# A mixture of experts beside attention: x gathers that run 16 experts ahead, half of the y gathers moved into the experts, Silu and evacuation on ScalarE

## The edit

The x buffers become a ring of 8 pairs, so that the gathers may run 16 experts ahead. ScalarE computes Silu in one activation and evacuates both experts' y; VectorE does neither, and computes the routing weights of all 16 token tiles in a row at the start of the experts. The rows of a token are sorted by address, thus by expert; the 3 lowest are gathered during the experts (48 gathers, in 3 passes of 16 tiles, into a ring of 8 buffers) and added by VectorE to `extra`. Each pass waits for the stores that it needs, a number that VectorE and TensorE compute from the routing. The batches gather the 3 remaining rows with 6 indirect DMAs, into 3 buffers, and are unrolled where before the middle ones ran in a loop. The last quarter of `y_rows` is filled from x at the start. Cut to its core:

```diff
     SI = shared_down_t.shape[0]
     SC = (SI + P - 1) // P
     SW = [min(P, SI - m * P) for m in range(SC)]
-    LATE = 4
+    EARLY = 3
+    LATE = K - EARLY
+    RING, Y_RING = 8, 8
     GROUPS, GT = 4, NT // 4
-    AHEAD = 6
...
+        xg = [[room(1, 2 * H).rearrange("p (s d) -> p s d", s=2) for _ in range(2)] for _ in range(RING)]
...
+        yg = [room(0, 2 * LATE * H).rearrange("p (s k d) -> p s k d", s=2, k=LATE) for _ in range(3)]
+        used[0] = (32 - Y_RING) * H
+        y_ring = [room(0, H) for _ in range(Y_RING)]
...
+            for v in range(E // 4 * SLOTS // T):
+                sp.dma_start(y_rows[3 * E // 4 * SLOTS + v * T:3 * E // 4 * SLOTS + (v + 1) * T, :], x).then_inc(y_begun, 16)
+
...
+                if isinstance(r, int):
+                    sp.wait_ge(y_begun, 16 * (E // 4 * SLOTS // T))
...
-            def gather_x(e, c, i, n):
-
-                if not isinstance(n, int) or n > 0:
-                    pool.wait_ge(xg_in[c][i], 32 * n)
-                    pool.wait_ge(xg_t_done[c][i], n)
+            def gather_x(e, c, i, m, n):
+
+                if not isinstance(m, int) or m > 0:
+                    pool.wait_ge(xg_in[c][i], 32 * m)
+                    pool.wait_ge(xg_t_done[i], n - RING + 1)
                 if isinstance(e, int):
                     rows = [slot_token[:, h, e:e + 1] for h in range(2)]
                 else:
                     pool.tensor_copy(idx_sb[c][i][:], slot_token[:, :, bass.ds(e, 1)].rearrange("p h o -> p (h o)")).then_inc(idx_ready[c][i], 1)
-                    pool.wait_ge(idx_ready[c][i], n - E // 4 + 1)
+                    pool.wait_ge(idx_ready[c][i], m - E // 2 // RING + 1)
                     rows = [idx_sb[c][i][:, h:h + 1] for h in range(2)]
                 pool.sem_inc(gathers_begun, 1)
...
 
-                def four(j):
+                def ring(j):
+                    for c in range(RING):
+                        for i in range(2):
+                            gather_x(2 * (RING * j + c) + i, c, i, r * (E // 2 // RING) + j, r * (E // 2) + RING * j + c)
+
+                repeat(pool, r, E // 2 // RING, ring)
+
...
+            def early():
+
+                pool.wait_ge(stores_needed_ready, 1)
+                for k in range(EARLY):
+                    needed = pool.value_load(stores_needed[0:1, k:k + 1], min_val=16, max_val=16 * (E // 4))
                     for c in range(2):
-                        for i in range(2):
-                            gather_x(4 * j + 2 * c + i, c, i, r * (E // 4) + j)
-
-                repeat(pool, r, E // 4, four)
-
-            def gather_extra(r):
+                        pool.wait_ge(y_stored[c], needed)
...
+                            pool.wait_ge(y_ring_used, q - Y_RING + 1)
+                            pool.sem_inc(gathers_begun, 1)
+                        pool.indirect_dma_start(y_ring[q % Y_RING], None, y_rows,
+                                                bass.IndirectOffsetOnAxis(ap=y_row[:, t, k:k + 1], axis=0)
+                                                ).then_inc(y_ring_in[q % Y_RING], 16)
...
+            def first(r):
+                experts(r)
+                pool.wait_ge(var2_ready, 1)
+                pool.tensor_scalar(var_eps[:], mean_var2[:, :, 1], EPS, None, ALU.add).then_inc(rstd2_step, 1)
+                pool.tensor_scalar(minus_mean[:], mean_var2[:, :, 0], -1.0, None, ALU.mult).then_inc(rstd2_step, 1)
+                pool.wait_ge(rstd2_step, 2)
+                pool.tensor_tensor(rstd2[:], var_eps[:], minus_half[:], ALU.pow).then_inc(rstd2_step, 1)
+                pool.wait_ge(rstd2_step, 3)
+                pool.tensor_tensor(shift2[:], minus_mean[:], rstd2[:], ALU.mult).then_inc(shift2_ready, 1)
+                early()
...
             pool.wait_ge(rounds_done, 1)
-
-            def two_batches(j):
-                for i in range(2):
-                    pool.wait_ge(yg_in[i], (2 * K - LATE) * 16 * j)
-                    pool.wait_ge(yg_late[i], LATE * 16 * j)
-                    pool.tensor_copy(yi_sb[i][:], y_row[:, bass.ds(2 * (2 * j + i), 2), :]).then_inc(yi_ready[i], 1)
-                    pool.wait_ge(yi_ready[i], j + 1)
-                    if not (isinstance(j, int) and j == 0):
-
-                        pool.wait_ge(routed_step, 2 * K * (2 * j + i - 2) + 2 * K - LATE + 1)
-                    pool.sem_inc(gathers_begun, 1)
-                    for q in range(2 * K):
-                        if q == 2 * K - LATE:
-                            pool.wait_ge(combined[i], j)
-                            pool.sem_inc(gathers_begun, 1)
-                        k, s = q // 2, q % 2
-                        pool.indirect_dma_start(yg[i][:, s, k, :], None, y_rows,
-                                                bass.IndirectOffsetOnAxis(ap=yi_sb[i][:, s, k:k + 1], axis=0)
-                                                ).then_inc(yg_in[i] if q < 2 * K - LATE else yg_late[i], 16)
-
-            two_batches(0)
-            with pool.Fori(1, NB // 2) as j:
-                two_batches(j)
+            for b in range(NB):
+                if b >= 3:
+                    pool.wait_ge(yg_in[b % 3], 2 * LATE * 16 * (b // 3))
+                    pool.wait_ge(combined, b - 2)
+                pool.sem_inc(gathers_begun, 1)
+                for q in range(2 * LATE):
+                    k, s = q // 2, q % 2
+                    pool.indirect_dma_start(yg[b % 3][:, s, k, :], None, y_rows,
+                                            bass.IndirectOffsetOnAxis(ap=y_row[:, 2 * b + s, EARLY + k:EARLY + k + 1], axis=0)
+                                            ).then_inc(yg_in[b % 3], 16)
...
-            def tanh(i, n):
+            def hidden(i, n):
                 act.wait_ge(up_done[i], n + 1)
-                act.wait_ge(hid_ready[i], n)
-                act.activation(th[i][:], bank[2 + i][:, 0:(i + 1) * SLOTS], ACT.Tanh, scale=0.5).then_inc(th_ready[i], 1)
+                act.wait_ge(y_done, n)
+                act.activation(hid[i][:], bank[2 + i][:, 0:(i + 1) * SLOTS], ACT.Silu).then_inc(hid_ready[i], 1)
 
             def y_evac(c, n, m):
                 act.wait_ge(y_done, n + 1)
                 act.wait_ge(y_stored[c], 16 * m)
-                act.copy(y_sb[c][:, 0, :, :].rearrange("p s d -> p (s d)"), bank[4][:]).then_inc(y_ready[0], 1)
+                for i in range(2):
+                    act.copy(y_sb[c][:, i, :, :].rearrange("p s d -> p (s d)"), bank[4 + i][:]).then_inc(y_ready[i], 1)
...
-            def hidden(i, n):
-
-                dve.wait_ge(th_ready[i], n + 1)
-                dve.wait_ge(y_done, n)
-                dve.scalar_tensor_tensor(out=hid[i][:], in0=th[i][:], scalar=1.0, in1=bank[2 + i][:, 0:(i + 1) * SLOTS],
-                                         op0=ALU.add, op1=ALU.mult).then_inc(hid_ready[i], 1)
-
-            def y_evac(c, n, m):
-
-                dve.wait_ge(y_done, n + 1)
-                dve.wait_ge(y_stored[c], 16 * m)
-                dve.tensor_copy(y_sb[c][:, 1, :, :].rearrange("p s d -> p (s d)"), bank[5][:]).then_inc(y_ready[1], 1)
...
+                def both(t):
+                    finish(r, t, 0)
+                    finish(r, t, 1)
+
+                repeat(dve, r, NT, both)
...
+                    dve.tensor_reduce(least_key[:], f_top[:, :, 0:EARLY].rearrange("p t k -> p k t"), AX_X, ALU.min).then_inc(least_ready, 1)
...
+                    dve.wait_ge(last_done, 1)
+                    dve.tensor_reduce(last_key[0:1, :], bank[7][0:1, 0:EARLY * P].rearrange("p (k t) -> p k t", k=EARLY),
+                                      AX_X, ALU.min).then_inc(last_ready, 1)
+                    dve.wait_ge(last_ready, 1)
+                    dve.tensor_scalar(last_quad[0:1, :], last_key[0:1, :], -1.0, ABOVE, ALU.mult, ALU.add).then_inc(last_ready, 1)
+                    dve.wait_ge(last_ready, 2)
+                    dve.tensor_scalar(last_quad[0:1, :], last_quad[0:1, :], (4 * SLOTS).bit_length() - 1, None, ALU.arith_shift_right).then_inc(last_ready, 1)
+                    dve.wait_ge(last_ready, 3)
+                    dve.tensor_scalar(stores_needed[0:1, :], last_quad[0:1, :], 16, 16, ALU.mult, ALU.add).then_inc(stores_needed_ready, 1)
+                    early()
+
+            def early():
                 dve.wait_ge(down_read, 2)
+                for q in range(EARLY * NT):
+                    k, t = q // NT, q % NT
+                    dve.wait_ge(y_ring_in[q % Y_RING], 16 * (q // Y_RING + 1))
+                    if q >= NT:
+                        dve.wait_ge(y_ring_used, q - NT + 1)
+                    dve.scalar_tensor_tensor(out=extra[:, t, :], in0=y_ring[q % Y_RING], scalar=weight[:, t, k:k + 1],
+                                             in1=extra[:, t, :], op0=ALU.mult, op1=ALU.add).then_inc(y_ring_used, 1)
...
-            def combine(b, i, n, rows):
-
-                before = 2 * K * b
+
+            def combine(b, rows):
+
+                before = (2 * LATE - 1) * b
```

(136 more changed lines are left out.)

123 lines of the change are left out of this document (63 added, 60 removed).

## The computation

```python
def _L0_attn_ref(x, qkv, o_proj, gamma, beta):        # S = 256, HIDDEN = KEY = 256
    x_norm = (x - mu) / jnp.sqrt(var + EPS) * gamma + beta
    q = x_norm @ qkv[:, :KEY]; k = x_norm @ qkv[:, KEY:2 * KEY]; v = x_norm @ qkv[:, 2 * KEY:]
    scores = jnp.einsum('bsk,btk->bst', q, k) * scale      # causal mask, softmax
    return (attn @ v) @ o_proj + residual

def _L0_ffn_ref(...):                                  # 2048 tokens, H = 256, E = 64, I = 176, K = 6
    probs = jax.nn.softmax(x @ gate_w.T, axis=-1)
    topk_w, topk_idx = jax.lax.top_k(probs, K)
    topk_w = topk_w / jnp.sum(topk_w, axis=-1, keepdims=True)
    h = jax.nn.silu(jnp.einsum('th,eih->tei', x, experts_w1))
    y = jnp.einsum('tei,ehi->teh', h, experts_w2)
    routed_out = jnp.einsum('teh,te->th', y, combine)      # combine: topk_w at topk_idx, else 0
    g, u = jnp.split(x @ shared_gate_up.T, 2, axis=-1)     # 2 * 352 columns
    return routed_out + silu(g) * u @ shared_down.T

xn = _layernorm(x)                                     # x: (8, 256, 256), float32
return x + _L0_attn_ref(xn, ...) * silu(_L0_ffn_ref(xn, ...))
```

## Baseline

| | us |
|---|---|
| time, median of 3 runs (lowest, highest) | 449.24 (448.81, 451.55) |
| profiled execution, its own time | 446.87 |
| profiled execution, its span | 444.8 |
| TensorE (PE) busy | 376.9 (85%) |
| VectorE (DVE) busy | 258.0 (58%) |
| GpSimd (POOL) busy | 252.8 (57%) |
| ScalarE (ACT) busy | 170.8 (38%) |

### Profiler output for the unedited kernel

One profiled execution on the slowest core, in us unless ns is written; L12 is line 12 of the kernel. 1 busy time (PEld: TensorE's weight loads), 2 busy tenths in 40 slices (PEclk: granted clock), 3 DMA queues, 4 the chain that ended last, 5 costly groups with the idle time before them and its releaser, 6 DMA issues.

```text
span 444.8 us, 7105 instructions
## 1 busy us (share of the span) xinstructions
PE 376.9 (85%) x2129; PEld 288.9 (65%) x2129; DVE 258.0 (58%) x899; ACT 170.8 (38%) x340; POOL 252.8 (57%) x289
## 2 busy tenths in 40 slices
PE   0977797999999999999999999947999999897120
PEld 0866575776776776777777777625888888685010
DVE  4699962644555545655444455401479877767536
ACT  2658732333343443443343343232534443341100
POOL 4432317655555556556556556027778787777771
PEclk9996989999999999999999999968999999998655
DMA  8570003788887888888888887323332433343341
GB/s 281 203 220 2 2 12 107 242 278 257 263 276 248 269 274 252 268 272 253 274 251 258 261 282 230 115 66 105 102 102 82 118 107 94 94 120 114 97 119 59
DMA packets 48645, 78.17 MB, mean 176 GB/s; under 512 B 6656, under 2 KB 32992, under 8 KB 48608
## 3 DMA queue, kind: packets, MB, share of 16 engines
q1 hardware_dynamic: 37152, 47.23, 32.7%
q0 software_dynamic: 10752, 29.37, 22.3%
q10 hardware_dynamic: 704, 1.12, 0.7%
HBM read 56.72 MB, written 20.97 MB: 175 GB/s over the span
## 4 chain that ended last, share of the span: by engine, by line
PE 64%; issue 10%; POOL 10%; DVE 10%; DMA 3%; ACT 2%; POOLq 0%; DVEq 0%; ACTq 0%
PE bank L1203 14%; PE bank L1220 12%; POOL space_a L509 9%; PE bank L1224 8%; PE bank L1191 7%; PE bank L1208 7%; PE bank L1137 4%; PE bank L1296 3%; PE bank L1147 2%; PE bank L1305 2%; PE bank L1315 1%; DVE space_b L768 1%; DVE space_a L770 1%; DMA space_a<-y_rows,yi_sb 1%; DVE space_b L988 1%
## 5 line engine op out<-in xcount | busy, mean ns | idle before, releaser
L450 POOL DMA_INDIRECT space_a<-xn_rows,slot_token x128 | 121.6, 950 | 101.3 <-issue 100.7
L509 POOL DMA_INDIRECT space_a<-y_rows,yi_sb x96 | 104.6, 1089 | 33.9 <-issue 26.8
L815 DVE SCALAR_TENSOR_TENSOR space_a<-space_a,bank 128x256 f32<-128x256 f32 x64 | 35.4, 554 | 56.5 <-ACT space_a L588 55.6
L1203 PE MATMUL bank<-space_a,w_sb 128*128 128x256 f32 x256 | 63.7, 392 | 0.0
L1220 PE MATMUL bank<-w_sb,space_a 128*128 128x256 f32 x256 | 60.9, 380 | 0.4 <-DVE space_a L815 0.4
L588 ACT ACTIVATE space_a<-bank 128x256 f32<-128x256 f32 x64 | 31.4, 491 | 65.0 <-PE bank L1208 47.7
L1203 PEld LDWEIGHTS bank<-space_a,w_sb 128*128 128x128 f32 x256 | 46.1, 189 | 15.3 <-issue 10.3
L1220 PEld LDWEIGHTS bank<-w_sb,space_a 128*128 128x128 f32 x256 | 46.1, 190 | 6.1 <-DVE space_a L815 0.8
L822 DVE COPY space_a<-bank 128x512 f32<-128x512 f32 x32 | 22.1, 692 | 44.8 <-PE bank L1224 44.8
L988 DVE SCALAR_TENSOR_TENSOR space_b<-space_a,wk_sb,space_b 128x256 f32<-128x256 f32 x92 | 38.4, 477 | 13.5 <-DMA space_a<-y_rows,yi_sb 13.5
L593 ACT COPY space_a<-bank 128x512 f32<-128x512 f32 x32 | 18.8, 586 | 70.2 <-PE bank L1224 70.2
(11 more groups left out here) (145 smaller groups left out, 499.8 us busy)
## 6 DMA issues: line engine op xcount, KB each, us to landing
y_rows<-space_a SPq DMA_DIRECT2D x32, 512.0 KB, 4.3
w_sb<-in_w_t SPq DMA_DIRECT2D x32, 352.0 KB, 4.2
w_sb<-in_w_main SPq DMA_DIRECT2D x32, 256.0 KB, 2.8
w2r_sb<-in_w_rest SPq DMA_DIRECT2D x64, 48.0 KB, 3.0
x_all<-in_x_rows SPq DMA_DIRECT2D x4, 512.0 KB, 8.6
xn_rows<-xn_all SPq DMA_DIRECT2D x4, 512.0 KB, 3.1
space_a<-xn_rows,slot_token POOLq DMA_INDIRECT x128, 3.7
out_rows<-space_b SPq DMA_DIRECT2D x8, 256.0 KB, 2.3
```

What stands on the lines that cost most here:

```text
L450: pool.indirect_dma_start(xg[c][i][:, h, :], None, xn_rows, bass.IndirectOffsetOnAxis(ap=rows[h], axis=0)).then_inc(xg_in[c][i], 16)
L509: pool.indirect_dma_start(yg[i][:, s, k, :], None, y_rows, bass.IndirectOffsetOnAxis(ap=yi_sb[i][:, s, k:k + 1], axis=0)).then_inc(yg_in[i ...
L815: dve.scalar_tensor_tensor(out=hid[i][:], in0=th[i][:], scalar=1.0, in1=bank[2 + i][:, 0:(i + 1) * SLOTS], op0=ALU.add, op1=ALU.mult).then ...
L1203: ins = pe.matmul(bank[2 + i][:, 0:SLOTS], w1_sb[c][:, i, k, 0:P], xg_t[i][:, k, :], start=k == 0, stop=k == HC - 1)
```

## Measured

The edit saved 5.5% of the run time.

The changed kernel takes 425.42 us (421.67 to 425.67); the kernel before took 449.02 us beside it. The ratio is 0.9453, with a 95% interval from 0.9415 to 0.9491: 5.5% faster, and 2.6 us under the forecast of 428. The profiled execution took 425.67 us, with a span of 423.9 us.

The account below looks back on a forecast made before the run. TensorE was to bound the expert loop and, with 48 of GpSimd's 96 y gathers moved ahead, the tail: 316.4 + 4 + 6 x 14.7 = 409 us, about 15 more for span 424, plus 4.4 for 428 us; range 419 to 439.

Parts of the forecast that it names:

- the forecast of 428: Whole kernel: span 424 us plus 4.4 us gives 428 us, range 419 to 439; faster by over 1% at 0.92.
- the 433.85 that the prediction names: Tail before the change: start of the last of GpSimd's 96 y gathers, one every 1.25 us, landing near 438.
- The expert loop cannot get shorter: Expert loop: TensorE is busy without a gap from 75 to 277 us, so gathering x further ahead cannot shorten it.
- The end near 287 us: Expert loop: TensorE stays the limit with ScalarE taking VectorE's share, so the loop still ends near 287 us.
- The x ring makes the room: Expert loop: x gathers, at 1.25 us, can be done near 225 to 235 us instead of following TensorE.
- The last early gather near 306: End of experts: last early y gather expected near 306 us, its data 2.7 us later.
- the 15th group's stores near 277: Experts: with evenly spread tokens, some third-lowest row lies in the 15th of 16 four-expert groups, stored near 277 us.
- Some 4 us lost before the first softmax: Before the batches: VectorE's first softmax, ready at 304.6 us before, waits for the last early gather's data; some 4 us lost.
- The rest of the sum: Tail: six batches at TensorE's 14.7 us, then last softmax, combination and store, about 15 us.
- The forecast span: Whole kernel: tail reaches 409 us, then about 15 us more, giving a span of 424 us.
- the last step, from span to time: Whole kernel: median before lies 4.4 us above its profiled span of 444.8, so span 424 gives 428 us.
- The strongest way to end slower: Experts: DMA share, 0.82, reaches its limit, weights come late, TensorE loses 1 us per pair, 32 in all: 460 us.

## Afterwards

### Why the prediction was right

**The main cause.** In the batches of the kernel before, GpSimd's gathers set the end. The prediction priced them at 1.25 us each, which is 15.0 us for the 12 of a batch, hardly more than the 14.7 us of TensorE's work. They took 17.6 us a batch ((420.44 - 297.12) / 7), as GpSimd's timeline of the kernel before shows with the first gathers of the first and the last batch, the longest gather and the last (which started at 435.26; the 433.85 that the prediction names is the last but one):

```profile
297.12 1.10 POOL L509 DMA_INDIRECT space_a<-y_rows,yi_sb  x1 [0.87 <-POOL yi_sb L498]
...
369.13 3.15 POOL L509 DMA_INDIRECT space_a<-y_rows,yi_sb  x1 [0.30 <-issue]
...
420.44 0.97 POOL L509 DMA_INDIRECT space_a<-y_rows,yi_sb  x1 [0.91 <-POOL yi_sb L498]
...
435.26 0.94 POOL L509 DMA_INDIRECT space_a<-y_rows,yi_sb  x1 [0.30 <-issue]
```

The change moves half of them to a time when GpSimd would have waited for TensorE, and TensorE sets the end. With only the early gathers and their additions put back into the batches the changed kernel took 447.07 us instead of 425.42, so that 21.65 of the 23.6 us gained hang on this step; with half of each batch's 12 gathers then left out, and all additions kept, it took 426.78. In the changed kernel a batch on TensorE is 14.66 us up to the last one, and the last gather starts 28 us before the end.

**The expert loop cannot get shorter.** The prediction took this from TensorE's busy time, 202 of 202 us at the full granted clock. That held: the loop took 215.1 us (76.92 to 292.03) after 215.5 (74.07 to 289.58). The end near 287 us that the prediction names was too early, but no term of its sum uses it. Silu and both evacuations on ScalarE, tried alone in the kernel before, measured 449.12 against 449.12 us. ScalarE's durations were forecast as those of the tanh, 384 and 598 ns, and were that. VectorE's busy time from 182 to 277 us fell from 48.5 to 11.8 us, and none of it was worth anything by itself.

**The x ring makes the room.** The prediction gave the ring no gain of its own, only an earlier end of the x gathers, 225 to 235 us; the last began at 233.47. With a ring of 2 pairs in the changed kernel they ended at 272 instead of 234, the first softmax opened 31.45 us later, and the kernel took 459.61 us, 2.5% more than before the change. So early y gathers without the ring, placed behind all x gathers as here, are a loss, and the ring without the early gathers is worth nearly nothing (447.07). An order that mixes early y gathers among the x gathers was not tried.

**The last early gather near 306.** It is the 48th, and it started at 305.31 and ended at 306.3. The number was right; the reason that the prediction gave, that the third pass waits for the 15th group's stores near 277, was not what set it. Only the first pass waited, 6.10 us, until 244.53; from there 48 gathers follow each other at 1.29 us (60.8 us over 47 intervals), and the later passes found their stores done.

**Some 4 us lost before the first softmax.** The prediction let the first softmax wait for the last early row. VectorE began it at 308.80, 4.2 us later than the 304.63 of before, which is the term's number; but the scores were there only at 306.9, as this execution's expert loop began and ended later, so the wait itself cost 1.9 us, half of the term. From there to the first batch on TensorE it took 12.6 us, where before it took 11.6 (304.63 to 316.19, both in the timelines): TensorE had been idle for 2.65 us while VectorE waited and opened the softmax, 0.80 us before, and the mean granted clock over this stretch was 0.73, where before it was 0.85. Two groups of eight products in it took 3.78 and 2.60 us, where before they took 3.17 and 2.13. The full level is 2.4 GHz; the lowest stretch here, 0.50 from 295 to 300 us, is 1.2 GHz. Wait and slower stretch together are near 3 us.

**The rest of the sum.** Six batches at 14.7 us: 88.1 measured (321.44 to 409.55) against 88.2. Then the last softmax to the end: 14.35 us (409.55 to 423.9) against 15. The forecast span was 424 and the profiled one 423.9, but part of that is luck: this execution's loop began 2.85 us later than in the profiled execution of before, which no term foresaw and for which no run found a cause (below). The 2.6 us by which the time was missed lie in the last step, from span to time: the prediction added 4.4 us, the distance of the median before from its profiled span, and after the change this distance was 1.5 (425.42 - 423.9). The difference of the medians, 23.6 us, is 2.7 us larger than that of the two spans, 20.9.

**The strongest way to end slower** was that gathers running ahead would fill the DMA engines and make TensorE wait for weights, up to 32 us. The DMA share rose to 0.88, and TensorE lost nothing: from 75 to 182 us it was busy for all 107.00.

**What the prediction did not see:** four gathers of y took 2.33 to 3.15 us in the kernel before, where most took 0.95, and the additions have to do with it: each of the four lies beside a run of six additions and ends 0.8 us after it. With all y gathers in the batches of the changed kernel, taking half of the additions away, which also left them mostly two at a time, gave 13.0 us (447.07 to 434.07), and in the two traces the first and the last gather came 12.7 us closer together (121.8 after 134.5 us). So up to 13.0 of the 21.65 us hang on how the additions stretch the gathers, which the prediction did not price; whether the additions' number or their coming in a row counts, this run does not separate. It leaves the kernel 8.7 us above the changed one, while halving the gathers with all additions kept leaves it 1.4 us above. The two overlap, since a gather that is not there cannot be stretched: with half of the gathers, none fell beside a run of eight additions or more.

### What to carry to other kernels

A stage that one engine fills without a gap is not shortened by relieving the others, but the idle time of those others in it is room: find work of a later stage that needs only part of this stage's results, and move it there, if the later stage is bound by the engine that has the room. Two steps that are worth nothing or a loss alone can pay together: here the deep x ring (nearly nothing alone) made GpSimd free 38 us sooner, and only then did the early gathers, which come behind all x gathers, fit. When two resources share a late stage, measure each alone, by leaving out half of one and then half of the other; what each gives back may overlap.

### What the runs showed of the hardware

Back-to-back additions on VectorE, here with two inputs in SBUF, can hold up GpSimd's work on an indirect DMA. With 12 additions a batch, partly eight or ten in a run, seven gathers took 2.39 to 3.55 us instead of 0.95, one beside each such run, and each ended 0.8 us after the run; with six additions, mostly two at a time, none was over 1.30. Not every run does it: in the kernel before, four of seven runs of six additions had such a gather, and beside the other three none was over 1.22. What decides stays open. The Trainium skill, in "SBUF — State Buffer", section "Who interferes with whom", says that a VectorE instruction with two SBUF inputs contends with a GpSimd instruction that reads SBUF. The trace agrees as far as a gather counts as such an instruction, since it takes its row numbers from SBUF (`y_row`): one beside a run of eight took 2.80 us. That the shared port is the way in which it happens is not shown by these runs.

The start of the expert loop differs between profiled executions by some 3 us: its first product began at 73.97 to 74.47 us in four profiled executions and at 76.24 to 77.48 in four others, with kernels that fill `y_rows` at the start and kernels that don't in both groups. Each of the eight is one execution of another kernel, so that it comes and goes between executions of the same kernel is likely, not shown: all four with the early start were 1.2 to 2.5 us faster than their kernel's median, and of the four with the late start two were 1.6 and 1.9 us slower and two within 0.3 us of it. A difference of this size between two spans is not to be read as an effect of a change.
